# Attention and feed-forward block in float32: where the context is divided and turned, and who ends the maxima

**Profiler page.** One profiled execution on the slowest core, in us unless ns is written; L12 is line 12 of the kernel. 1 busy time (PEld: TensorE's weight loads), 2 busy tenths in 40 slices (PEclk: granted clock), 3 DMA queues, 4 the chain that ended last, 5 costly groups with the idle time before them and its releaser, 6 DMA issues. The chain is left out here.

```text
span 3571.7 us, 116306 instructions
## 1 busy us (share of the span) xinstructions
PE 3511.5 (98%) x44204; PEld 1713.4 (48%) x44204; DVE 3171.5 (89%) x3872; ACT 2593.0 (73%) x4817; POOL 617.8 (17%) x907
## 2 busy tenths in 40 slices
PE   9999999999999999999999999999999979999998
PEld 5524444444444444444444444444444436777776
DVE  7989999999999999999999999999999938888887
ACT  5638888888888888888888888888888863333443
POOL 0000000000000000000000000000000007777776
PEclk9969999999999999999999999999999989999999
DMA  7821112020202011111112020202020011111110
GB/s 211 212 48 23 33 16 39 8 42 6 42 9 39 16 33 20 27 24 23 30 17 37 11 42 6 42 5 42 11 38 6 5 29 38 40 41 43 40 40 22
DMA packets 214304, 129.96 MB, mean 36 GB/s; under 512 B 153196, under 2 KB 206084, under 8 KB 210844
## 3 DMA queue, kind: packets, MB, share of 16 engines
q1 hardware_dynamic: 213926, 123.95, 16.0%
HBM read 81.43 MB, written 42.47 MB: 35 GB/s over the span
## 5 line engine op out<-in xcount | busy, mean ns | idle before, releaser
L707 ACT ACTIVATE probs<-ring 128x512 f32<-128x512 f32 x4096 | 2229.5, 598 | 498.8 <-PE ring L588 440.5
L717 DVE TENSOR_REDUCE slot_max<-max_bank 128x1 f32<-128x1024 f32 x2048 | 2397.9, 1215 | 191.2 <-PE max_bank L588 190.8
L588 PE MATMUL ring<-q_stack,k_stack 104*32 104x512 bf16 x16384 | 1440.1, 379 | 10.5 <-ACT probs L707 5.9
L588 PE MATMUL max_bank<-k_stack,q_stack 102*32 102x512 bf16 x16384 | 1274.0, 384 | 12.5 <-DVE slot_max L717 4.6
L612 PE MATMUL pv_bank<-probs,v_step 128*32 128x512 f32 x8192 | 1065.2, 592 | 0.2 <-ACT probs L707 0.2
L588 PEld LDWEIGHTS max_bank<-k_stack,q_stack 102*32 102x32 bf16 x16384 | 446.6, 97 | 700.7 <-issue 274.0
L588 PEld LDWEIGHTS ring<-q_stack,k_stack 104*32 104x32 bf16 x16384 | 460.0, 95 | 664.0 <-ACT probs L707 299.4
L556 POOL TENSOR_TENSOR v_step<-ones 128x64 f32<-128x64 f32 x64 | 19.8, 309 | 2464.7 <-PE pv_bank L612 2464.6
L612 PEld LDWEIGHTS pv_bank<-probs,v_step 128*32 128x32 f32 x8192 | 262.8, 110 | 196.5 <-ACT probs L707 1.1
L949 PE MATMUL gu_bank<-gate_up_T,xqT 128*128 128x352 f32 x1024 | 328.1, 464 | 1.6 <-ACT xqT L1041 1.6
L949 PEld LDWEIGHTS gu_bank<-gate_up_T,xqT 128*128 128x128 f32 x1024 | 185.2, 190 | 97.8 <-ACT xqT L1041 13.8
(11 more groups left out here) (94 smaller groups left out, 1895.4 us busy)
## 6 DMA issues: line engine op xcount, KB each, us to landing
k_stack<-k_parts SPq DMA_DIRECT2D x96, 256.0 KB
q_stack<-q_parts SPq DMA_DIRECT2D x90, 256.0 KB
q_parts<-parts_q SPq DMA_DIRECT2D x64, 192.0 KB, 3.2
k_parts<-parts_k SPq DMA_DIRECT2D x64, 192.0 KB, 3.4
xT<-in_xT SPq DMA_DIRECT2D x16, 512.0 KB, 3.9
context<-ctxn SPq DMA_DIRECT2D x256, 32.0 KB, 2.5
ctx_in<-context SPq DMA_DIRECT2D x64, 128.0 KB, 2.1
x_in<-in_x SPq DMA_DIRECT2D x64, 128.0 KB, 2.1
```

The source lines that it names most:

```text
L588: mm = nc.tensor.matmul(out[32 * s:32 * s + 32, cols:cols + QC], lhs[0:rows, at + 32 * s:at + 32 * s + 32], rhs[0:rows, rhs_at:rhs_at + QC ...
L707: nc.scalar.activation(probs[:, t % (2 * HG), :], ring[RING_AT["score", t] % 3][:], ACT.Exp).then_inc(exped, 1)
L717: nc.vector.tensor_reduce(smax[:, n:n + 1], mbank[n % 2][:], axis=AX.X, op=ALU.max).then_inc(mslot, 1)
```

**Old kernel.**

| what | value |
|---|---|
| time, median of 3 | 3573.74 us (3571.3 to 3574.21) |
| the profiled execution | 3573.75 us, its span 3571.7 us |
| granted TensorE clock, mean | 0.988 |
| PE, PEld busy | 3511.5 us (98%), 1713.4 us (48%) |
| DVE busy | 3171.5 us (89%) |
| ACT busy | 2593.0 us (73%) |
| POOL busy | 617.8 us (17%) |

**Reference program.**

```python
B, S, E, H, D = 4, 2048, 256, 16, 16
q, k, v = (split_heads(x @ W + b) for W, b in ((Wq, bq), (Wk, bk), (Wv, bv)))
scores = einsum('bhqd,bhkd->bhqk', q, k) * scale + slopes[:, None, None] * rel
ctx = einsum('bhqk,bhkd->bhqd', softmax(scores), v)
x = layernorm(x + (ctx @ Wo + bo))
def ffn(x):                      # fp4_linear(x, w) = fp4(x) @ fp4(w).T, F = 704
    h = silu(fp4_linear(x, w_gate)) * fp4_linear(x, w_up)
    return fp4_linear(h, w_down)
x = layernorm(x + ffn(x))
```

**Change tried.** In attention, GpSimd (`split_max`) now casts and subtracts the maxima's two parts, and VectorE turns them after one more slot (`turn_max`); `slot_max` has two buffers; two more slots of the next step's maxima are taken early (12 groups instead of 13). GpSimd still multiplies the context by the inverse denominators; VectorE then turns it back (`turn_back`), and it is stored transposed, as (E, tokens). The second block loads it so and uses it as the weights of the output product, without TensorE's transposes and ScalarE's copy.

```diff
@@ -46,7 +46,7 @@
 PER_GROUP = SLOTS // KT
 FREE_TICKS = (HG * 4, HG * 10)
 TURN = 32
-MAX_GROUPS = 13
+MAX_GROUPS = 12
 EARLY = PER_GROUP * (KT - MAX_GROUPS)
 STRIPS = P // 32
 QUERY_PARTS = (0, 1, 2, 0, 1, 0)
@@ -409,9 +409,10 @@
         vb = [sb(f"v_step{j}", [P, KT, HG, 32]) for j in range(2)]
         probs = sb("probs", [P, 2 * HG, QC])
         turned = sb("ctx_turned", [P, QC // TURN, TURN])
-        ctxn = sb("ctxn", [P, QC // TURN, D])
+        ctxn = sb("ctxn", [P, QC // TURN, TURN])
+        ctxT = sb("ctx_by_row", [P, QC])
         rden = sb("rden", [P, QC // TURN])
-        smax = sb("slot_max", [P, SLOTS])
+        smax = sb("slot_max", [P, 2, SLOTS])
         negm = sb("neg_max", [P, QT, HG])
         mparts = sb("max_parts", [P, 2, HG, QT], bf16)
         mrows = sb("max_rows", [P, TURN], bf16)
@@ -424,7 +425,7 @@
         mscore, mslot = sem("max_scores_done"), sem("slot_max_done")
         pv, v_ready, ones_ready = sem("pv_done"), sem("v_ready"), sem("ones_ready")
         ctx_turned, ctx_rden = sem("ctx_turned"), sem("ctx_rden")
-        ctx_norm, ctx_stored = sem("ctx_normed"), sem("ctx_stored")
+        ctx_norm, ctx_back, ctx_stored = sem("ctx_normed"), sem("ctx_turned_back"), sem("ctx_stored")
         m_neg, m_hi, m_lo, m_turned = sem("m_neg"), sem("m_hi"), sem("m_lo"), sem("m_turned")
         m_stored, m_rows = sem("m_rows_stored"), sem("m_rows_loaded")
         HEAD_STORES = 16 * HG
@@ -508,14 +509,14 @@
                     dst = qst[unit(it) % 2][K_MAX:K_ALL, :].rearrange("r (h t) -> r h t", h=HG)
                     sp.dma_start(dst[:, :, ((it % 2) * 2 + j) * QC:((it % 2) * 2 + j + 1) * QC], scratch["max"]).then_inc(m_rows, 16)
 
-                cdst = scratch["ctx"].rearrange("(b c n w) (g h e) -> b c g h w n e", b=B, c=S // QC, w=TURN, g=NG, h=HG)
+                cdst = scratch["ctx"].rearrange("(g e) (b c t) -> b c g e t", b=B, c=S // QC, g=NG)
 
                 def store_ctx(it, j):
-                    sp.wait_ge(ctx_norm, 2 * it + j + 1)
+                    sp.wait_ge(ctx_back, 2 * it + j + 1)
                     d = cdst[bass.ds(unit(it) // NG, 1), bass.ds((it % 2) * 2 + j, 1), bass.ds(unit(it) % NG, 1)]
                     for h in range(HG):
-                        sp.dma_start(d[:, :, :, h:h + 1].rearrange("b c g h w n e -> (b c g h w) n e"),
-                                     ctxn[TURN * h:TURN * h + TURN]).then_inc(ctx_stored, 16)
+                        sp.dma_start(d[:, :, :, h * D:(h + 1) * D, :].rearrange("b c g e t -> (b c g e) t"),
+                                     ctxT[TURN * h:TURN * h + D, :]).then_inc(ctx_stored, 16)
 
                 load_rest()
                 store_max(0, 0)
@@ -549,7 +550,8 @@
                 for j in range(2):
                     nc.gpsimd.memset(vb[j][:], 0.0).then_inc(v_set, 1)
                 nc.gpsimd.memset(ones[:], 1.0).then_inc(v_set, 1)
-                pool.wait_ge(v_set, 3)
+                nc.gpsimd.memset(ctxn[:], 0.0).then_inc(v_set, 1)
+                pool.wait_ge(v_set, 4)
 
                 def copy(it, j):
 
@@ -561,22 +563,36 @@
                 def normalise(step, first):
 
                     if not first:
-                        pool.wait_ge(ctx_stored, HEAD_STORES * step)
+                        pool.wait_ge(ctx_back, step)
                     pool.wait_ge(ctx_rden, step + 1)
-                    nc.gpsimd.tensor_tensor(ctxn[:], turned[:, :, 0:D], rden[:].unsqueeze(2).to_broadcast([P, QC // TURN, D]),
+                    nc.gpsimd.tensor_tensor(ctxn[:, :, 0:D], turned[:, :, 0:D], rden[:].unsqueeze(2).to_broadcast([P, QC // TURN, D]),
                                             ALU.mult).then_inc(ctx_norm, 1)
 
+                def split_max(step):
+
+                    by_head = negm[:].rearrange("p t h -> p h t")
+                    pool.wait_ge(m_neg, step + 1)
+                    if not (isinstance(step, int) and step == 0):
+                        pool.wait_ge(m_turned, step)
+                    nc.gpsimd.tensor_tensor(mparts[:, 0], by_head, ones[:, 0:HG, :, 0], ALU.mult).then_inc(m_hi, 1)
+                    pool.wait_ge(m_hi, step + 1)
+                    nc.gpsimd.tensor_tensor(mparts[:, 1], by_head, mparts[:, 0], ALU.subtract).then_inc(m_lo, 1)
+
+                split_max(0)
                 for j in range(2):
                     copy(0, j)
+                split_max(1)
                 for j in range(2):
                     pool.wait_ge(pv, KT * (1 + j))
                     copy(1, j)
                     normalise(j, j == 0)
+                    split_max(2 + j)
                 with pool.Fori(2, LAST + 1) as it:
                     for j in range(2):
                         pool.wait_ge(pv, KT * (2 * it + j - 1))
                         copy(it, j)
                         normalise(2 * it + j - 2, False)
+                        split_max(2 * it + j)
                 for j in range(2):
                     normalise(2 * LAST + j, False)
 
@@ -712,24 +728,20 @@
 
             @block.vector
             def _(dve):
-                def reduce_slot(slots, n):
+                def reduce_slot(slots, n, par):
                     dve.wait_ge(mscore, slots + (n + 1))
-                    nc.vector.tensor_reduce(smax[:, n:n + 1], mbank[n % 2][:], axis=AX.X, op=ALU.max).then_inc(mslot, 1)
-
-                def finish_max(slots, step):
+                    nc.vector.tensor_reduce(smax[:, par, n:n + 1], mbank[n % 2][:], axis=AX.X, op=ALU.max).then_inc(mslot, 1)
+
+                def finish_max(slots, step, par):
 
                     dve.wait_ge(mslot, slots + SLOTS)
                     if not (isinstance(step, int) and step == 0):
                         dve.wait_ge(m_lo, step)
-                    nc.vector.tensor_reduce(negm[:].rearrange("p t h -> p (t h)"), smax[:].rearrange("p (n a) -> p n a", a=2),
+                    nc.vector.tensor_reduce(negm[:].rearrange("p t h -> p (t h)"), smax[:, par].rearrange("p (n a) -> p n a", a=2),
                                             axis=AX.X, op=ALU.max, negate=True).then_inc(m_neg, 1)
-                    by_head = negm[:].rearrange("p t h -> p h t")
-                    dve.wait_ge(m_neg, step + 1)
-                    if not (isinstance(step, int) and step == 0):
-                        dve.wait_ge(m_turned, step)
-                    nc.vector.tensor_copy(mparts[:, 0], by_head).then_inc(m_hi, 1)
-                    dve.wait_ge(m_hi, step + 1)
-                    nc.vector.tensor_tensor(mparts[:, 1], by_head, mparts[:, 0], ALU.subtract).then_inc(m_lo, 1)
+
+                def turn_max(step):
+
                     if not (isinstance(step, int) and step == 0):
                         dve.wait_ge(m_stored, 16 * step)
                     dve.wait_ge(m_lo, step + 1)
@@ -746,11 +758,19 @@
                     dve.wait_ge(ctx_turned, step + 1)
                     nc.vector.reciprocal(rden[:], turned[:, :, D]).then_inc(ctx_rden, 1)
 
+                def turn_back(step, first):
+
+                    dve.wait_ge(ctx_norm, step + 1)
+                    if not first:
+                        dve.wait_ge(ctx_stored, HEAD_STORES * step)
+                    nc.vector.transpose(ctxT[:], ctxn[:].rearrange("p n w -> p (n w)")).then_inc(ctx_back, 1)
+
                 for n in range(SLOTS):
-                    reduce_slot(0, n)
-                finish_max(0, 0)
+                    reduce_slot(0, n, 0)
+                finish_max(0, 0, 0)
+                turn_max(0)
                 for n in range(EARLY):
-                    reduce_slot(SLOTS, n)
+                    reduce_slot(SLOTS, n, 1)
                 at = EARLY + PER_GROUP
 
                 regs = registers(dve, "dve_base", 2)
@@ -761,6 +781,7 @@
                     if last:
                         turn_ctx(step - 1, False)
                         invert(step - 1)
+                        turn_back(step - 1, False)
                         return
                     dve.get_value_cache().nocache = True
                     for n in range(EARLY, SLOTS):
@@ -768,16 +789,23 @@
                             turn_ctx(step - 1, isinstance(it, int) and step == 1)
                         if n == at + 1 and not first:
                             invert(step - 1)
-                        reduce_slot(slots, n)
-                    finish_max(slots, step + 1)
-                    if not (isinstance(it, int) and it == LAST):
+                        if n == at + 3 * PER_GROUP and not first:
+                            turn_back(step - 1, isinstance(it, int) and step == 1)
+                        reduce_slot(slots, n, 1 - j)
+                    finish_max(slots, step + 1, 1 - j)
+                    if isinstance(it, int) and it == LAST:
+                        turn_max(step + 1)
+                    else:
                         for n in range(EARLY):
-                            reduce_slot(slots + SLOTS, n)
+                            reduce_slot(slots + SLOTS, n, j)
```

(42 more changed lines are left out.)

**Effect.** The edit saved 0.53% of the run time.

The changed kernel takes 3554.11 us (median of 5, 3551.38 to 3554.8) against 3573.52 us for the kernel before on the same chip (median of 5): ratio 0.9947, 95% interval 0.9933 to 0.996. It is faster by 19 us, half a per cent, and 1 us from the forecast of 3553.

The account below looks back on a forecast made before the run. The prediction took TensorE to pace attention, and a ring of VectorE and GpSimd to hold the second block's tile. Its sum was 3573.7 - 20 (steps) + 2 (start) - 3 (second block) = 3553 us, between 3536 and 3568.

Parts of the forecast that it names:

- That GpSimd takes two of the operations: End of attention's maxima: cast and subtraction leave VectorE, a slot precedes the turn, so each interruption is 0.2 to 0.3 us.
- The added transposition: Attention, mid-step: turning the context back costs VectorE 0.7 us, like the context's first transposition, which causes no visible stall.
- The terms for attention: Attention: -20 us over 63 steps, and 2 us once for two more early slots and the longer way over GpSimd.
- the shorter interruption: End of attention's maxima: 0.32 of 0.41 us a step given back on 63 steps, -20 us.
- 2 us for the start: Attention's start: two more slots before the first step and the longer way over GpSimd cost 2 us once.
- part of the stall: Attention: about 0.4 us of each 42.01 us step is a stall of TensorE, at VectorE's 0.9 us ending the maxima.
- The second block, said to gain 3 us and not 14: Second block: TensorE loses two transposes a tile, ScalarE a copy, but the unchanged ring limits the gain to 3 us.
- The reason given: Second block: the ring of VectorE and GpSimd holds the tile at 9.7 us, and the change leaves it alone.
- the two wait only for each other: Second block: VectorE's x waits for rstd 36.7 us, GpSimd's rs_tie for h_inverse 75.4 us, and for nothing else.
- The way to slower: Attention: GpSimd's halves over 1.2 us stall VectorE; with the added transposition TensorE loses 0.3 us more a step, 3591 us; slower 0.06.

**Why the prediction was right, and where it was off.**

**The main cause.** The kernel is faster, for the most part, because VectorE no longer stands away from TensorE's maxima banks for 0.9 us at the end of each step's maxima. TensorE paces attention (before the change it was busy for 2635 of the 2647 us from 223 to 2870), and VectorE, which reduces TensorE's two maxima banks in turn, has only 0.24 us to spare per 2.60 us group. In the old order the reduction, the cast, the subtraction and the turn ran one behind the other from 1525.21 to 1526.09, and TensorE lost 0.3 us. Now 0.13 us pass before VectorE is at a slot again, and the ordinary step (the median of 63) fell from 41.90 to 41.62 us, about 18 us in all. The kernel gained 19: another 4 us in steps of another kind, told below, less 3 us at the start. Put back in a row on VectorE, with all the rest of the change kept, the four operations brought the ordinary step back to 41.90 us and the time to that of before (ratio 1.0002, 0.9993 to 1.0012). This part alone, on the kernel before, took 3557.0 us against 3572.8, with an ordinary step of 41.60 us.

**That GpSimd takes two of the operations.** The prediction counted this as part of the means. It isn't needed: with cast and subtraction left on VectorE, each behind a slot of its own, the kernel took 3553.6 us and the ordinary step 41.61 us. Interruptions of 0.1 to 0.7 us are absorbed by the two banks, one of 0.9 us is not. The longest absorbed one is the context's transposition. VectorE and then TensorE around it, in the kernel before:

```profile
1533.45 2.36 DVE L717 TENSOR_REDUCE slot_max<-max_bank 128x1 f32<-128x1024 f32 x2 [0.24 <-PE max_bank L588]
1535.72 0.71 DVE L743 STREAM_TRANSPOSE ctx_turned<-pv_bank 128x512 f32<-128x512 f32 x1
1536.35 1.19 DVE L717 TENSOR_REDUCE slot_max<-max_bank 128x1 f32<-128x1024 f32 x1
```

```profile
1538.42 0.61 PE L588 MATMUL ring<-q_stack,k_stack 104*32 104x512 bf16 x8
1538.85 0.61 PE L588 MATMUL max_bank<-k_stack,q_stack 102*32 102x512 bf16 x8
```

TensorE goes on to its maxima bank after the usual 0.43 us. The Trainium skill, "Perfetto Trace Analysis", section "Optimization Strategy", says that the same gap repeating on the engine that should be saturated can mean that there is too little room for the next tile, too few buffers for one. The trace shows such a gap, 0.3 us once a step behind two banks; here it was closed without a third one, by cutting the interruption up. No run tried a third bank.

**The added transposition, said to be free in mid-step.** It was, to within 0.04 us. It takes 0.7 us of VectorE a step, and the ordinary step is 41.61 to 41.64 us in the five kernels with it and the short interruptions, and 41.60 without it, where only the maxima's part was changed.

**The terms for attention.** The prediction gave back 0.32 us in each of 63 steps for the shorter interruption, -20 us, and took 2 us for the start. From first to last context it is -22.0 us, and the first context comes 3.3 us later. The shorter interruption is worth about 0.28 us a step, -18 us. The other 4 us are a term that the prediction didn't have: of the seven steps in the kernel before that are about 1 us longer than the rest, one is left. The prediction had taken their mean share for part of the stall (0.41 us a step, where the ordinary step shows 0.3). Of the 3.3 us, 1.3 were there before the first step began (the first neg_max at 224.6 us, not 223.3; other runs of the changed kernel had it at 223.7 to 224.3), and 2.0 came between first neg_max and first context: 52.6 us before, 54.6 after, and 53.0 where 13 groups were kept, so that the two extra slots are about 1.6 of them.

**The second block, said to gain 3 us and not 14.** From the last context to the end it took 658.0 us, 0.4 less than before. Other runs with the same second block took 658.4 and 659.0, so that nothing is gained that stands clear of the scatter. The 3 us was a hedge with nothing behind it, and the step that failed in size. That the sum came out about 1 us off is in part luck: 2 us too little gain for the steps stood against 2.6 us too much for this block and 1.3 us too little cost for the start.

The reason given, that VectorE and GpSimd hold the tile (128 tokens) in a ring, was right. By the names of the tiles that they write, VectorE's x waits for GpSimd's rstd, GpSimd's rs_tie for VectorE's h_inverse, and GpSimd's xq for VectorE's x_small. Both engines are busy less than TensorE, yet the ring has no room. The kernel before from 2950 to 3550 us: the length, and then busy us (and instructions) of PE, PEld, DVE, ACT and POOL, the granted clock, the DMA share and GB/s:

```profile
2950.00:3550.00 600.00, 598.40 (x2581) 420.06 (x2580) 515.68 (x1166) 238.32 (x553) 472.38 (x673) 1.00 0.12 38
```

With the two transposes a tile put back on TensorE the kernel took 3554.6 us, where the changed kernel took 3554.1, and the tile 9.60 us both times, averaged from the first to the last; with GpSimd's nmean (a multiplication by -1) left out, 0.17 us of the ring, it took 3543.9 us and the tile 9.44. The 0.22 us a tile that TensorE saved went into a longer wait for xqT, ScalarE's copy of the turned xq (weight loads waited 25.4 us for it, 11.0 before).

That the two wait only for each other, as the prediction said, is not quite so: VectorE's x_big also waits for ScalarE's x_c, 22.4 us in the 550 from 2950 to 3500. That wait has room. In the changed kernel x_big waited 0.44 us and took 0.74; with nmean out and the transposes back, it waited 0.65 and took 0.54. Wait and operation together are 1.18 and 1.19 us.

The chain that ended last pointed elsewhere. In the profile before it put 17% of the span on PE and 1% on DVE. TensorE's records in the second block show next to no idle time there, and the chain stays on an engine that waits for nothing. The chain before, and then after:

```profile
PE 17%; DVE 1%; POOL 0%; issue 0%; ACT 0%; DMA 0%; SPq 0%; POOLq 0%; ACTq 0%; DVEq 0%
```

```profile
PE 8%; POOL 4%; issue 3%; DVE 2%; ACT 1%; DMA 0%; POOLq 0%; ACTq 0%; SPq 0%; DVEq 0%
```

TensorE was close behind: with nmean left out and the transposes put back, it paced the tile itself at 9.63 us in the timeline, where the ring of the changed kernel takes 9.71 (GpSimd's xq at 2986.14 and 2995.85). So before the change, with its transposes, TensorE stood within 0.1 us of the ring, and only the ring was the limit. The Trainium skill, "Perfetto Trace Analysis", section "Identifying the Most-Contended Engine", warns that TensorE's matmul busy share is no good measure of how close one is to the roofline. In this case's trace it was no good measure of the room left either: after the change TensorE was busy for 588 of 600 us, and 0.22 us of work a tile could be added without cost.

**The way to slower.** The prediction's strongest rival was that GpSimd would need over 1.2 us for its two operations and hold VectorE up. They took 0.53 us from start to end, and VectorE stood still for them 1.4 us in the whole run.

**The context's new way** shows in no time of its own. It cut the DMA packets from 214304 to 95521 and took ScalarE's copy away, but ScalarE was waiting in that block already (162.7 us for nbias alone, from 2950 to 3500), and from the last context to the first z it is 47.6 us before and 47.7 after. The first output product no longer waits for the context to be turned; it waits 11.8 us for the load of wo.

**Left open.** What the gap of about 1 us in every eighth step is, and which part of the change removes it. There are one or two in each of the six kernels that have both the 12 groups and the context's new way, also with the maxima ended in a row (mean step 41.91 us, not 42.01); with 13 groups and the old way, but the new maxima, five long steps stayed. No run separated the two. Nor does the time of the kernel with the maxima in a row show the gain (ratio 1.0002): the profile before comes from a set of executions in which that kernel took 3573.5 us, and next to this run it took 3571.0.

**What to carry to other kernels.**

Where one engine feeds another through two banks and the consumer has a tenth of slack (here 0.24 us in 2.60), look at the longest stretch in which the consumer does something else, and not only at its sum: the same small operations cost nothing one by one behind slots, and a stall of 0.3 us every time in a row (41.61 and 41.90 us a step). A mean over steps can mix two effects; look at the median and at the longest too. Before taking work from an engine that is busy 99% of a stage, follow the waits of the others; if two of them wait for each other in every tile and neither for the busy engine, that ring may set the time, as here. To tell such a near tie apart, put work back on the busy engine and take a little from the ring.

**What was not expected of the hardware.**

A GpSimd operation on 128x16 took 0.22 to 0.23 us, only 0.05 more than VectorE's 0.18 for the cast and the subtraction (GpSimd casts by a multiplication with ones), and GpSimd had started 0.26 us after neg_max's start. Two such operations on another engine fit into one reduction of 1.2 us.
